# First block: one split per batch, its opening reordered, and products of zeros on PE during the first waits

### Which function is being tuned?

```python
mod = (silu(c) @ wmod).reshape(4, 6, 1, 128)     # sa, ca, ga, sb, cb, gb; ga, gb kept away from 0
h = layernorm(x) * (1 + ca) + sa
x = x + ga * attention(h)    # 16 heads of 8; q and k: plain part + rotary part; v; softmax; Wo
h = layernorm(x) * (1 + cb) + sb
x = x + gb * stack(h)        # 6 layers: local attention (windows of 32, 16 heads of 64), then a gated MLP
```

### Which lines change?

In the opening: x is loaded batch by batch with a semaphore each, batch 0 first, then wmod, cT, ident, vecs, the two down-projections, and the other batches. Ten transfers (weights, tables, selg, onesc) are issued from ACT's queue ahead of its first step. Each step waits for what it needs alone. The conditioning (mod) moves from the head of every list to places of its own. The clears of k3 move from POOL to DVE, behind the conditioning. DVE clears q3m, and PE multiplies these zeros: three products at once, one ahead of the first hT, half of one ahead of the first ct.

In packs: q and k are split once per batch (parts: ACT rounds to qk_hi, DVE takes the rest qk_lo), and pack is two f32r products with two selecting matrices, one for the parts that are to be rounded and one for the rests. ACT moves the result straight to q3 or k_all. DVE's step and lam go; selg is 4 times as large, lands in pT's room, and POOL rounds it.

In the second block: DVE's half of xs_lo moves to POOL, behind POOL's own half. Both tables of places are changed throughout; the places that the text speaks of are shown.

```diff
 PLACES_A = {
+    "mod": dict(tensor=-13.2, vector=-12.1, scalar=-15.2),
-    "norm": dict(vector=-11.9, scalar=-10.6, gpsimd=-12.7),
+    "norm": dict(vector=-12.7, scalar=-10.3, gpsimd=-11.85),
-    "qk": dict(vector=-8.2),
+    "qk": dict(vector=-8.1),
+    "parts": dict(vector=-7.9, scalar=-7.9),
-    "pack": dict(tensor=-6.2, vector=-6.0, scalar=-6.0, gpsimd=-5.4),
+    "pack": dict(tensor=-6.45, scalar=-6.45, gpsimd=-5.7),
...
-AFTER, UNIT = 33.3, 0.69
-EARLY = 11.1
+AFTER, UNIT = 33.9, 0.69
+EARLY = 10.8
 PLACES = {
-    "shift_parts": dict(vector=-0.05, gpsimd=-0.35),
+    "shift_parts": dict(gpsimd=-0.4),
-    "swap": dict(sync=0.45),
-    "rotate": dict(gpsimd=1.4),
+    "swap": dict(sync=0.75),
+    "rotate": dict(gpsimd=1.45),
-    "fetch": dict(sync=1.45),
+    "fetch": dict(sync=1.9),
...
+        def idle_products(n, columns):
+            for _ in range(n):
+                engine.matmul(bank(0)[:, 0:columns], q3m[:, 0, 0:P].bitcast(F32), q3m[:, 1, 0:columns].bitcast(F32), start=True,
+                              stop=True)
+        pe.wait_ge(s_warm, 1)
+        idle_products(3, T)
+        pe.wait_ge(s_ident, 16)
...
+            if step == ("hT", 0):
+                idle_products(1, T)
+            if step == ("ct", 0, 0):
+                idle_products(1, T // 2)
...
             elif kind == "pack":
                 b, n, g = k
-                pe.wait_ge(s_qk, nth_a["qk", b, n])
+                pe.wait_ge(s_selg, 1)
+                pe.wait_ge(s_qk_lo, nth_a["parts", b, n])
                 pe.wait_ge(*bank_a.free(*step))
-                engine.matmul(bk, selg[:, g, :], qkT[:, b % 2, n, :], start=True, stop=True).then_inc(fills, 1)
+                engine.matmul(bk, selg[:, n, 0, g, :], qk_hi[:, n, :], start=True, stop=False)
+                engine.matmul(bk, selg[:, n, 1, g, :], qk_lo[:, n, :], start=False, stop=True).then_inc(fills, 1)
...
     (vector)
+        engine.memset(q3m[:, :, :].bitcast(F32), 0.0).then_inc(s_warm, 1)
...
+                for k_ in k3:
+                    engine.memset(k_[:, :, :, :].bitcast(F32), 0.0).then_inc(s_k3z, 1)
...
             elif kind == "rope":
+                dve.wait_ge(s_a, 16 * 10)
-                dve.wait_ge(s_qk, nth_a["qk", b, n] - 1)
+                dve.wait_ge(s_qk_lo, nth_a["parts", b, n] - 1)
...
+            elif kind == "parts":
+                b, n = k
+                dve.wait_ge(s_qk_hi, nth_a[step])
+                engine.tensor_tensor(qk_lo[:, n, :], rot[:, 0, :], qk_hi[:, n, :].bitcast(F32), ALU.subtract).then_inc(s_qk_lo, 1)
...
-            elif kind == "pack":
-                dve.wait_ge(s_hi, nth_a[step])
...
-                engine.scalar_tensor_tensor(out=k_all[:, g % 2, :] if n else q3[b % 2][:, g, :], in0=hi[:, :].bitcast(F32),
-                                            scalar=lam[:, n:n + 1], in1=bk, op0=ALU.mult, op1=ALU.add).then_inc(empties, 1)
...
-            elif kind == "shift_parts":
-                f, = k
-                rows, late = halves[1]
-                hi_, lo_ = (w_[rows, f % NXS, WIN + late:] for w_ in (xs_hi, xs_lo))
-                dve.wait_ge(s_xhi, 2 * f + 2)
-                engine.tensor_tensor(lo_, rT[rows, f % B, 0:T - late], hi_.bitcast(F32), ALU.subtract).then_inc(s_xlo[1], 1)
...
     (scalar)
+        engine.dma_start(wq3[:, :, :], a["wq3"].rearrange("w k n -> k w n")).then_inc(s_a, 16)
...
+        engine.dma_start(selg_raw, a["selg"].rearrange("p n w g m -> p (n w g m)")).then_inc(s_a, 16)
...
+            elif kind == "parts":
+                b, n = k
+                act.wait_ge(s_qk, nth_a[step])
...
+                engine.copy(qk_hi[:, n, :], rot[:, 0, :]).then_inc(s_qk_hi, 1)
             elif kind == "pack":
...
+                if n:
+                    engine.activation(k_all[:, g % 2, :], bk, ACT.Identity, bias=onesc[:, 0:1]).then_inc(empties, 1)
+                else:
+                    engine.copy(q3[b % 2][:, g, :], bk).then_inc(empties, 1)
...
     (gpsimd)
-                    for k_ in k3:
-                        engine.memset(k_[:, :, :, :].bitcast(F32), 0.0).then_inc(s_fill, 1)
+                    pool.wait_ge(s_a, 16 * 10)
+                    engine.tensor_copy(selg[:, :, :, :, :].rearrange("p n w g m -> p (n w g m)"), selg_raw).then_inc(s_selg, 1)
...
             elif kind == "shift_parts":
                 f, = k
-                rows, late = halves[0]
...
+                for j, (rows, late) in enumerate(halves):
+                    hi_, lo_ = (w_[rows, f % NXS, WIN + late:] for w_ in (xs_hi, xs_lo))
+                    pool.wait_ge(s_xhi, 2 * f + j + 1)
+                    engine.tensor_tensor(lo_, rT[rows, f % B, 0:T - late], hi_.bitcast(F32), ALU.subtract).then_inc(s_xlo, 1)
+                    pool.wait_ge(s_xlo, 2 * f + j + 1)
...
     (sync)
+        engine.dma_start(x0[:, 0:TT, :], a["x"][0].rearrange("(t p) d -> p t d", p=P)).then_inc(s_x[0], 16)
+        engine.dma_start(wmod[:, :], a["wmod"]).then_inc(s_wmod, 16)
+        engine.dma_start(cT[:, :], a["cT"]).then_inc(s_c, 16)
```

More of the change, by code:

```diff
@@ L168, in order_a @@
                     put(place + half + c / 2, "weighted", b, g, half, c)
-    start = [(-20.0, ("mod",))] * (engine in ("tensor", "vector", "scalar"))
-    return start + [(place, step) for place, _, step in sorted(timed)]
+    return [(place, step) for place, _, step in sorted(timed)]
 def tile(n):
@@ L431, in build @@
     for step in plan_a["scalar"]:
-        if step[0] in ("xT", "hT", "ct", "oT", "norm2", "rT"):
+        if step[0] in ("xT", "hT", "ct", "pack", "oT", "norm2", "rT"):
             bank_a.drain("act", *step)
     for step in plan_a["vector"]:
-        if step[0] in ("mod", "rope", "v", "pack", "maxima", "peaks", "divide", "proj"):
+        if step[0] in ("mod", "rope", "v", "maxima", "peaks", "divide", "proj"):
             bank_a.drain("dve", *step)
     norms_a = [step for step in plan_a["vector"] if step[0] in ("norm", "norm2")]
-    s_const = sem("s_const_loaded")
-    s_x = sem("s_x_loaded")
+    s_const, s_ident, s_wmod = sem("s_const_loaded"), sem("s_ident_loaded"), sem("s_wmod_loaded")
+    s_k3z, s_warm = sem("s_k3_zeros"), sem("s_operands_of_idle_products")
+    s_x = [sem(f"s_x{b}_loaded") for b in range(B)]
+    s_c, s_down = sem("s_c_loaded"), sem("s_wd_loaded")
     s_a = sem("s_weights_a_loaded")
@@ L571, in tensor @@
                 pe.wait_ge(s_mod, 3)
-                pe.wait_ge(s_x, 48)
+                pe.wait_ge(s_wmod, 16)
+                pe.wait_ge(*bank_a.free(*step))
                 for j in range(6):
@@ L1288, in gpsimd @@
                 f, = k
-                rows, late = halves[0]
-                hi_, lo_ = (w_[rows, f % NXS, WIN + late:] for w_ in (xs_hi, xs_lo))
-                pool.wait_ge(s_xhi, 2 * f + 1)
-                engine.tensor_tensor(lo_, rT[rows, f % B, 0:T - late], hi_.bitcast(F32), ALU.subtract).then_inc(s_xlo[0], 1)
+                for j, (rows, late) in enumerate(halves):
[3 more added lines that the diff above has]
+                    pool.wait_ge(s_xlo, 2 * f + j + 1)
             elif kind == "feature_major":
@@ L1487, in constants @@
     c["ropes"] = np.ascontiguousarray(np.repeat(np.sin(r), 2, axis=1).T * sgn[:, None])
-    selg, onesc = np.zeros((P, NG, P), f), np.zeros((P, 1), f)
-    lam = np.zeros((P, 2), f)
-    for g in range(NG):
-        for h in range(AG):
-            for k in range(3):
-                for d in range(AD):
-                    selg[(AG * g + h) * AD + d, g, 32 * h + AD * k + d] = 1
-    for h in range(AG):
-        onesc[32 * h + 3 * AD, 0] = lam[32 * h + 3 * AD, 1] = 1
-        lam[32 * h + 2 * AD:32 * h + 3 * AD, 0] = -1
-        lam[32 * h + AD:32 * h + 2 * AD, 1] = -1
-    c.update(selg=selg, onesc=onesc, lam=lam)
+    selg, onesc = np.zeros((P, 2, 2, NG, P), f), np.zeros((P, 1), f)
+    blocks = (((0, 1), (2,)), ((0, 2), (1,)))
+    for g, h, d, n, part in itertools.product(range(NG), range(AG), range(AD), range(2), range(2)):
+        for k in blocks[n][part]:
+            selg[(AG * g + h) * AD + d, n, part, g, 32 * h + AD * k + d] = 1
+    onesc[3 * AD::32, 0] = 1
+    c.update(selg=selg, onesc=onesc)
     half = np.arange(0, DH, 2, dtype=f)
```

154 lines of the change are left out of this document (75 added, 79 removed).

### What does the profiler show before the change?

How to read it: one execution, slowest core, us unless ns; L and a number is a source line. 1 busy time by engine, 2 the same in 40 slices (tenths; PEclk the granted TensorE clock), 3 DMA queues, 4 the chain that set the end, 5 groups by cost and what they waited for, 6 DMA issues and landing times.

```text
span 1973.7 us, 49730 instructions
## 1 busy us (share of the span) xinstructions
PE 1808.0 (92%) x19284; PEld 1227.4 (62%) x19284; DVE 1682.5 (85%) x2794; ACT 1190.9 (60%) x2134; POOL 1272.3 (64%) x1650
## 2 busy tenths in 40 slices
PE   6999999789989999999999999999999999999986
PEld 2444444366666666666666676666666666676764
DVE  3777786799889989898999899998999899989982
ACT  1455566456666566656665666666656665666654
POOL 5112012577678777777876887767877778777761
PEclk9999999899999999999999999999999999999998
DMA  2000001345455555555555555545564546455552
GB/s 57 1 1 6 6 1 55 104 167 178 151 171 177 173 164 165 175 165 165 172 177 165 169 171 178 181 144 182 163 195 156 169 157 194 161 182 163 179 163 66
DMA packets 189287, 274.87 MB, mean 139 GB/s; under 512 B 23358, under 2 KB 85372, under 8 KB 188924
## 3 DMA queue, kind: packets, MB, share of 16 engines
q1 hardware_dynamic: 189052, 271.69, 42.4%
HBM read 71.33 MB, written 52.43 MB: 63 GB/s over the span
## 4 chain that ended last, share of the span: by engine, by line
DVE 37%; PE 34%; issue 10%; POOL 10%; ACT 8%; DMA 0%; SPq 0%; POOLq 0%; DVEq 0%; ACTq 0%
DVE turned L931 11%; DVE kz L951 11%; PE psum L558 4%; DVE rd L967 3%; PE psum L774 3%; PE psum L614 3%; PE psum L735 3%; POOL u L1313 3%; PE psum L637 3%; PE psum L560 2%; PE psum L559 2%; PE psum L746 2%; PE psum L714 2%; DVE smax L958 2%; PE psum L628 2%
## 5 line engine op out<-in xcount | busy, mean ns | idle before, releaser
L931 DVE SCALAR_TENSOR_TENSOR turned<-psum,vecs,tabs 128x1024 f32<-128x1024 f32 x384 | 487.9, 1271 | 18.4 <-POOL u L1313 6.8
L1108 ACT ACTIVATE sq<-psum 128x512 f32<-128x512 f32 x384 | 226.2, 589 | 112.3 <-PE psum L560 112.2
L1302 POOL TENSOR_TENSOR sdiff<-sdiff,rqs 128x512 f32<-128x512 f32 x192 | 201.1, 1047 | 126.9 <-DVE sdiff L963 121.2
L1313 POOL TENSOR_TENSOR qT<-turned,swapped 128x512 f32<-128x512 f32 x192 | 242.8, 1287 | 52.9 <-PE psum L714 50.7
L951 DVE TENSOR_TENSOR kz<-u,psum 64x512 f32<-64x512 f32 x384 | 259.4, 675 | 4.0 <-PE psum L702 0.7
L1313 POOL TENSOR_TENSOR u<-turned,swapped 128x512 f32<-128x512 f32 x192 | 242.1, 1282 | 14.6 <-DMA swapped<-turned 14.4
L1286 POOL TENSOR_TENSOR px<-px,rd 128x512 f32<-128x512 f32 x192 | 201.4, 1049 | 73.1 <-DVE rd L969 73.0
L558 PE MATMUL psum<-xs_hi,wqk_hi 128*128 128x512 f32 x384 | 183.6, 478 | 61.0 <-DVE turned L931 60.3
L735 PEld LDWEIGHTS psum<-pxT,v 128*64 128x64 f32 x6144 | 194.7, 138 | 69.5 <-issue 63.3
L735 PE MATMUL psum<-pxT,v 128*64 128x64 f32 x6144 | 221.2, 225 | 1.9 <-DMA pxT<-scratch 1.0
L746 PEld LDWEIGHTS psum<-onT,wo 128*128 128x128 f32 x1536 | 197.1, 191 | 21.4 <-issue 7.0
(11 more groups left out here) (182 smaller groups left out, 3710.2 us busy)
## 6 DMA issues: line engine op xcount, KB each, us to landing
swapped<-turned SPq DMA_DIRECT2D x384, 256.0 KB, 2.5
scratch<-pt SPq DMA_DIRECT2D x192, 256.0 KB, 2.2
pxT<-scratch SPq DMA_DIRECT2D x384, 128.0 KB, 2.9
v<-v SPq DMA_DIRECT2D x192, 192.0 KB, 2.5
w_raw<-in_wqkv SPq DMA_DIRECT2D x36, 256.0 KB, 3.1
v<-v SPq DMA_DIRECT2D x144, 64.0 KB, 2.2
wo<-in_wo SPq DMA_DIRECT2D x12, 256.0 KB, 3.3
w_raw<-in_w SPq DMA_DIRECT2D x12, 170.5 KB, 2.7
```

The source lines that it names most:

```text
L931: engine.scalar_tensor_tensor(out=turned[:, n % NROT, :, :], in0=both, scalar=vec(("ks" if which else "qs", i)), in1=tabs[:, 2 * which:2 * ...
L1108: engine.activation(sq[:, n % NSQ, :], bank(n % 2), ACT.Square).then_inc(s_sq, 1)
L1302: engine.tensor_tensor(sdiff[:, :, :], sdiff[:, :, :], r_, ALU.mult).then_inc(s_weigh, 1)
L1313: engine.tensor_tensor(u[:, n % GT, :] if which else qT[:, m_, :], turned[:, n % NROT, 0, :], swapped[:, n % NSWAP, :], ALU.add).then_inc( ...
```

### How fast was the old version?

| | |
|---|---|
| median of 3 runs | 1975.84 us (1966.84 to 1978.34) |
| profiled execution | 1975.51 us |
| its span, first to last instruction | 1973.7 us |
| PE busy | 1808.0 us (92%) |
| DVE busy | 1682.5 us (85%) |
| POOL busy | 1272.3 us (64%) |
| ACT busy | 1190.9 us (60%) |

### What did the forecast say?

The first block was taken as bound by PE, the second as near even between PE and DVE. Opening 8, packs 12 and second block 11 sum to 31 us off 1975.5, giving 1944, range 1916 to 1974.

### Faster or slower?

Run time went down by 1.3%.

The changed kernel takes 1945.79 us (median of 4 runs, 1943.06 to 1946.45); the kernel before, beside it, 1971.38 (1966.84 to 1978.34). The ratio is 0.9869, 95% interval 0.984 to 0.9899: 1.3% faster. The forecast was 1944.

The account below looks back on a forecast made before the run.

Parts of the forecast that it names:

- Opening: Up to the first block's first maxima: they start at 38.8 instead of 46.83 us, 8 us gained, bounds 3 and 13.
- the clears: Opening, on DVE: two clears of k3 at 7.06 us each, 14.1 for both, from 11.9 to 26.0, decide its end.
- Idle products: Opening, on PE: products of zeros count nothing, hidden by the clears; without the clears worth about 5 us.
- Packs: First block: two rounded products replace a 4-byte one, 0.5 us less for 28 packs; 12 us taken, between 4 and 18.
- the round trip of rounding and rest: Packs: next ropes wait for qk, ACT's rounding and DVE's rest; at worst 1 us for each of six.
- Second block: DVE's half of xs_lo goes to POOL, 24 times, 1.48 us each off DVE: 11 us gained, between -15 and 35.
- The many small shifts of places: Tables of places: most shifts are under 0.3 of a unit and no row prices an order; put at nothing.
- The price named for POOL: Second block: rotations queued behind xs_lo on POOL come 0.82 us a pass later; 2 us, all exposed 20.
- slow each other: Second block: xs_lo's pieces on DVE (709 ns least, 1477 median) and POOL (1264, 1722) were said to slow each other.
- DVE was the limit all along: Rival, second block: each of the 24 pieces counts and the new order keeps what is freed; 1920 us, chance 0.17.
- nothing in the second block: Rival: PE's own work takes over where xs_lo leaves the chain, 20 us remain; 1955 us, chance 0.21.
- late swaps: Rival, second block: each of 96 swap transfers 1.5 us late, half on the path, 72 us; 2016 us, chance 0.09.

Follow-up runs that it names:

- e9: The kernel before with xs_lo whole on POOL at POOL's old place, all else as before; 1968.89 us, ratio 0.9996 to the kernel before.
- e3: The changed kernel without PE's products of zeros, DVE still clearing q3m; 1953.44 us, measured a single time.
- e5: The changed kernel with both clears of k3 back on POOL; 1942.74 us, ratio 0.9869 to the kernel before.
- e6: The changed kernel with both clears of k3 back on POOL and without PE's products of zeros; 1944.16 us, ratio 0.9869 to the kernel before.
- e4: The changed kernel with two more products in each of the 32 packs, whose result is overwritten; 1960.38 us, ratio 0.9947.
- e1: The changed kernel with DVE's half of xs_lo put back, all other places new; 1967.92 us, ratio 0.9993 to the kernel before.
- e11: The changed kernel with SP's places alone (swap, fetch, values, write_out) put back to the old ones; 1940.31 us, ratio 0.9846.
- e2: The changed kernel with the second block's old places, xs_lo staying whole on POOL; 1955.42 us, ratio 0.9919 to the kernel before.
- e10_clear_after_mod: The changed kernel with k3's clears on POOL, the first waiting until DVE has finished the conditioning; 1938.86 us, ratio 0.9837.
- e12: The changed kernel with k3's clears on POOL, the first behind the conditioning, and SP's old places; 1930.24 us, ratio 0.9787.

### Why the prediction came out, step by step

**The sum: 31 forecast, 25.6 measured between the medians.** The forecast took its 31 us from an execution of 1975.5, 4 us above the median of the kernel before in this set; from 1971.38 the same sum would have given 1940. That 1944 came within 2 us is luck in part: the base was too high and the terms were too large.

**Opening: 8 forecast, 5.6 measured; the mis-sized term is the clears.** Against the opening of e9 it is 44.60 - 41.22 = 3.4. The prediction took 7.06 us each from the row of pxT; both clears took from 9.89 to 26.97, 17.1, so 8.5 each. The row of pxT counts the instruction without the gap ahead of it: 0.38 us at its 2048 elements, 1.65 at 8192. Row and gap together give 1.04 to 1.05 ns per element at either size. The row of pxT with its gap, in the timeline of the kernel before:

```profile
378.91 1.76 DVE L916 MEMSET pxT<- 128x2048 f32 x1 [0.38 <-issue]
```

The Trainium skill (VectorE: DVE Perf Modes, section Zero memsets can be issued as uint32 (trn2)) has such a clear at one cycle per element, 8.53 us by its clock as an estimate; the trace agrees with it and not with the prediction, which held the row for the better witness. By that rule the opening was to gain 8 - 2.9 = 5.1. That the term was not further off is luck: the conditioning ended 2 us earlier than forecast, which covered two thirds of the clears' 3. Of these 2 us, 0.8 are sig, which ran at 6.44 instead of 7.2, and 1.2 the conditioning products, 1.47 us instead of 2.70 behind the zeros. Behind the clears 14.25 us passed to the first maxima instead of 12.8, as the first key pack took 0.79 + 0.63 us, at half the later pace, and as PE has eight products of values (L620) and the next group's packs of q and k ahead of the maxima: POOL's casts were done at 40.01.

**Idle products: nothing forecast, at most 0.7 us; 1.4 measured.** The step named the clears as cover, but forgot the conditioning products that stand ahead of the clears. Behind them the cover held (e3, a single run), and without it the zeros gave 4.1 to the first maxima (e5, e6) where 5 were said.

**Packs: 12 forecast, 14.2 measured to the first split, 11.8 to the fourth pass.** e4 supports the reason, PE being the limit there. Whether the round trip of rounding and rest costs the 2 us that were taken off is not shown: the 2.4 us between the two measures have no term in the prediction, and the same stretches differ by 2 us between the two traces of the old first block.

**Second block: 11 forecast, 11.1 in twenty passes measured, but not by the mechanism put forward.** Right were DVE's lost 1.48 us and the wait of PE for turned: 43.3 us of it fell to 21.9. The chain bears that out: DVE's xs_lo stood on it in 12 of the twenty passes before, and none of xs_lo does after. Wrong was "The many small shifts of places I put at nothing". The move alone, with the old places, changed nothing that can be measured (e9), because POOL came late; the places alone cost (e1), and there DVE's piece stands on the chain almost everywhere. The price named for POOL was that of the rotations queued behind xs_lo, and POOL's second half was said to end no later than DVE's did; with the old places it was POOL's xs_lo itself that became PE's wait. "Next late there is PE itself, or POOL" had named it. Which of the new places does it stays open; SP's are excluded by e11. That the two pieces of xs_lo "slow each other" is not what the earlier trace rows shows: POOL's piece is over at 513.73, before DVE's starts at 514.07, and what runs beside DVE's is POOL's px:

```profile
513.95 1.05 POOL L1286 TENSOR_TENSOR px<-px,rd 128x512 f32<-128x512 f32 x1 [0.21 <-DVE rd L969]
```

The sum did not suffer from it: 1.48 is what DVE lost, and POOL's two pieces took 2.45 us from 495.06 of the trace after, where 2.54 were said.

**Rivals.** The case that DVE was the limit all along (1920) and the case of nothing in the second block (1955) lie to both sides of the measured time. The second is what came with the old places: 1955.42 in e2. The late swaps came about in kind: POOL's wait for swapped rose from 11.6 us to 36.9, one of the signs that the prediction named for being wrong, and the old places of SP are 0.1 to 0.3 us a pass better. But over the twenty passes that is some 6 us at most and not 72.

### What carries over to other kernels?

Take the price of an instruction from the start of one to the start of the next, with the idle time printed ahead of it, and not from its row: a long clear hides a fifth of its time there. A step moved to an engine pays only with its place in that engine's order, so price the pair; a move tried alone can show nothing and still be half of a gain. Look first whether the engine that is to take the step waits at that place or is waited for: the trace before the change tells. A long clear on POOL belongs behind DVE's short steps that others wait for.

### What did the runs show of the hardware?

A POOL clear held up DVE's smallest steps. In `e5_clears_pool` (timeline of the opening), POOL's clear runs from 7.44 to 14.36, and DVE's steps of 8 elements end only with it; in `e10_clear_after_mod` the clear starts behind them:

```profile
7.44 6.92 POOL L1287 MEMSET k_even<- 128x8192 f32 x1
...
8.95 0.18 DVE L839 COPY mod<-psum 128x24 f32<-128x24 f32 x1 [1.61 <-PE psum L592]
9.17 5.22 DVE L841 TENSOR_SCALAR mod<-mod 128x8 f32<-128x8 f32 x1
9.25 5.15 DVE L842 TENSOR_SCALAR rot<-mod 128x8 f32<-128x8 f32 x1
9.32 5.08 DVE L843 SCALAR_TENSOR_TENSOR rot<-mod 128x8 f32<-128x8 f32 x1
```
```profile
9.16 0.17 DVE L841 TENSOR_SCALAR mod<-mod 128x8 f32<-128x8 f32 x1
...
9.94 6.92 POOL L1288 MEMSET k_even<- 128x8192 f32 x1 [2.44 <-DVE mod L848]
```

From 0.17 to 5.22 us for the same step. The copy from PSUM to mod just before it, also under the clear, took its usual 0.18. Nor are all of DVE's steps held: in the kernel before, the first two ropes, which read PSUM, took 0.75 us each (from 28.06 and from 29.68) under POOL's second clear, as much as the third behind it (31.39):

```profile
24.37 6.92 POOL L1252 MEMSET k_odd<- 128x8192 f32 x1
```

The Trainium skill (GPSIMD Engine Reference, section 8. Key points) says that POOL shares its SBUF interfaces with VectorE, to the cost of DVE instructions in a two-port mode or with two SBUF inputs; the trace agrees that there is contention, and shows its size here: the three steps ended only with the whole POOL instruction.

The granted clock alone does not tell the pace of the opening. Before the change it is shown as 1.00 while rope passes took 0.9 us; after, it is shown as 0.91 up to 20 us, with passes of 0.43, which I read as the upper level of 2.4 GHz, and 0.68 from 20 to 40, where the next ropes, behind 7.40 us of idle PE, took 3.55 us for four passes. What the zeros do shows better in the six rope products of the first batch: in all ten traces with zeros they took 2.81 to 2.88 us, without zeros 5.45 to 5.46 in three (before, e9, e6) and 3.15 in e3. So the upper level came with the zeros every time, but it is not theirs alone: e3 reached it without them, although the work ahead is the same on PE as in e6, and why is not shown.

Two executions of one opening can lie 2 us apart: the kernel before and e9 share it, with first maxima at 46.83 and 44.60; e10 and e12 share theirs, with 32.84 and 35.10. What differs is PE's pace, as the products of values show, before and in e9:

```profile
36.86 1.91 PE L601 MATMUL psum<-wuv,ctkv 64*128 64x128 f32 x8
```
```profile
36.79 1.05 PE L601 MATMUL psum<-wuv,ctkv 64*128 64x128 f32 x8
```

Differences of that size in the opening, e3's 1.4 among them, rest on rows inside it and not on the landmark alone.
